# Where the expert weights are split and the routing norm is measured: in the second cross-attention instead of the expert phase

## The diff under test

The nine experts' weights are loaded and split in the cross-attention, four of the 27 parts a batch: loads at step 60, high halves on ScalarE at 83, low halves on VectorE at 98, and stores of both halves to DRAM at 100. The staging tiles lie in columns of linear weights that earlier stages used. The expert phase loads the halves ready-made, the shared expert's in one transfer and the eight others behind it. For the first seven batches VectorE also takes the statistics of the routing norm in the cross-attention, and GpSimd their power; the eighth batch's are taken in the expert phase as before. The tables of the routing and of the shared expert are the same.

```diff
+EARLY = 7
+def routing_norm(nc, es, r):
+    r.mo_mv = es.enter_context(nc.sbuf_tensor("nx_mv", [P, EARLY, NJ, 2], F32))
+    r.mo_rstd = es.enter_context(nc.sbuf_tensor("nx_rstd", [P, EARLY, NJ], F32))
...
+        r.halves = nc.dram_tensor("mo_halves", (E_ + 1, P, 2, 3, NW), F16, kind="Internal").ap()
...
-          "OUT": (85, 85), "RES": (78, 85), "BIAS": 80}
+          "OUT": (85, 85), "RES": (78, 85), "BIAS": 80, "MSTAT": 94, "MRSTD": 90}
+WEIGHTS = {"LOAD": 60, "HIGH": 83, "LOW": 98, "STORE": 100}
+NU, NUNITS = 4, 27
...
+            def load_weights(u):
+                s, n = divmod(u, 3)
+                if u >= NU:
+                    sp.wait_ge(w_low, u - NU + 1)
+                sp.dma_start(wstage[u % NU].rearrange("p (c n) -> p c n", c=NI if n == 2 else NC),
+                             d[("m_gate", "m_up", "m_down")[n]][s].rearrange("(c p) n -> p c n", p=P)).then_inc(w_loaded[u % NU], 16)
+            def store_weights(u):
+                s, n = divmod(u, 3)
+                sp.wait_ge(w_low, u + 1)
+                for q in range(2):
+                    sp.dma_start(r.halves[s][:, q, n, :], whalf[u % NU][q]).then_inc(w_stored[u % NU], 16)
...
+                        pool.tensor_tensor(r.mo_rstd[:, b, :], mvar[:], norm.power[:], ALU.pow).then_inc(mo_rstd, 1)
...
+            def high_weights(u):
+                act.wait_ge(w_loaded[u % NU], 16 * (u // NU + 1))
...
+                act.activation(whalf[u % NU][0], wstage[u % NU], ACT.Copy, scale=WS).then_inc(w_high, 1)
...
+            def routing_statistics(b):
+                ve.wait_ge(x_ready, b + 1)
+                for j in range(NJ):
+                    ve.bn_stats(mstats[:, j, :], r.X[:, b * BT + j * D:b * BT + (j + 1) * D]).then_inc(mo_step, 1)
...
+                for i in range(NJ):
+                    ve.bn_aggr(r.mo_mv[:, b, i, :], mstats[:, i, :]).then_inc(mo_step, 1)
...
+            def low_weights(u):
+                ve.wait_ge(w_high, u + 1)
+                ve.scalar_tensor_tensor(out=whalf[u % NU][1], in0=wstage[u % NU], scalar=WS, in1=whalf[u % NU][0],
+                                        op0=ALU.mult, op1=ALU.subtract).then_inc(w_low, 1)
...
-SPLIT = {"LOAD": (-105, -83, -71), "WHI": (-58, -42, -34), "WLO": (-42, -28, -19)}
-SPLIT_PERIOD = 35
...
-            for t in range(START, END):
-                for s, n in due(t, "LOAD"):
-                    load_weights(s, n)
-
+            sp.dma_start(sh[:].rearrange("p q n w -> p (q n w)"), r.halves[0].rearrange("p q n w -> p (q n w)")).then_inc(sh_in, 16)
+            for e in range(E):
+                sp.dma_start(wall[:, e * EW:(e + 1) * EW], r.halves[e + 1].rearrange("p q n w -> p (q n w)")).then_inc(wall_in, 16)
             sp.wait_ge(consts, 1)
             sp.dma_start(xs[PAD:PAD + P, :], padt[:]).then_inc(padded, 16)
             sp.wait_ge(tail_ready, 1)
...
                 for b, _ in due(t, "RSTD"):
-                    norm.pool(pool, b)
+                    if b >= EARLY:
+                        norm.pool(pool, b - EARLY)
...
             def apply(b):
-                norm.apply(ve, r, b, (lambda: ve.wait_ge(hi_ready, b)) if b else None)
+                if b >= EARLY:
+                    ve.wait_ge(norm.rstd_ready, b - EARLY + 1)
+                if b:
+                    ve.wait_ge(hi_ready, b)
+                for j in range(NJ):
+                    mean, rstd = (r.mo_mv[:, b, j, 0:1], r.mo_rstd[:, b, j:j + 1]) if b < EARLY else (norm.mv[:, j, 0:1], norm.rstd[:, j:j + 1])
...
                 for b, _ in due(t, "STAT"):
-                    norm.statistics(ve, r, b)
+                    if b >= EARLY:
+                        statistics(b)
...
-                for s, n in due(t, "WLO"):
-                    split(s, n)
...
                 if n == 0:
-                    pe.wait_ge(w_lo, 2)
+                    pe.wait_ge(sh_in, 16)
                     pe.wait_ge(xt_ready, 2)
...
-            pe.wait_ge(w_lo, 3 * (E + 1))
+            pe.wait_ge(wall_in, 16 * E)
```

More of the change, by code:

```diff
@@ L1012, in build @@
         r.x1_keys = nc.dram_tensor("x1_keys", (P, B, NP_, P), F16, kind="Internal").ap()
+        r.halves = nc.dram_tensor("mo_halves", (E_ + 1, P, 2, 3, NW), F16, kind="Internal").ap()
         r.x1_queries = nc.dram_tensor("x1_queries", (2, 2, P, NC, T), F16, kind="Internal").ap()
+        routing_norm(nc, es, r)
         with ExitStack() as es1:
@@ L1691, in cross1_phase @@
                              "out_read", "x_ready"))
+        w_loaded, w_stored = [sem(f"w_loaded{i}") for i in range(NU)], [sem(f"w_stored{i}") for i in range(NU)]
+        w_high, w_low = sem("w_high"), sem("w_low")
+        more = [sb(f"whalf{i}", [P, 2, NW], F16) for i in range(2)]
+        context = ctx32[:].rearrange("p c n -> p (c n)").bitcast(F16).rearrange("p (q w) -> p q w", q=2)
+        wstage = [w[:, c, 0:2 * NW].bitcast(F32) for w in (r.wh, r.wl) for c in range(2)]
+        whalf = [[t[:, q, :] for q in range(2)] for t in more + [context]] + [[t[:].rearrange("p c n -> p (c n)") for t in (ctxh, ctxl)]]
+        mstats, mvar = sb("mstats", [P, NJ, 6]), sb("mvar", [P, NJ])
+        mo_step, mo_var, mo_rstd = sem("mo_step"), sem("mo_var"), sem("mo_rstd")
         place, K = CROSS1, CROSS1_PERIOD
@@ L1705, in due, with weights_due @@
                     if rest == 0 and (AHEAD if kind in FRONT else 0) <= b < nb]
+        def weights_due(t, kind):
+            n, rest = divmod(t - WEIGHTS[kind], K)
+            return range(NU * n, min(NU * (n + 1), NUNITS)) if rest == 0 and n >= 0 else []
         PE_ORDER = ("MAIN", "MAX", "XT", "Q", "MT", "AV", "TO", "YT", "OUT")
@@ L1781, in _ @@
                         stack(b)
+                for u in weights_due(t, "STORE"):
+                    store_weights(u)
+                for u in weights_due(t, "LOAD"):
+                    load_weights(u)
+            for i in range(NU):
+                sp.wait_ge(w_stored[i], 32 * len(range(i, NUNITS, NU)))
+            sp.wait_ge(mo_rstd, EARLY)
         @block.gpsimd
@@ L1842, in _ @@
                     add_bias(b)
+                for b, _ in due(t, "MRSTD"):
+                    if b < EARLY:
+                        pool.wait_ge(mo_var, b + 1)
+                        pool.tensor_tensor(r.mo_rstd[:, b, :], mvar[:], norm.power[:], ALU.pow).then_inc(mo_rstd, 1)
         @block.scalar
@@ L1885, in turned_y @@
                 act.activation(yhl[:, :, c, :], banks(r, bank["YT", b, c]).bitcast(F16).rearrange("p (q t) -> p q t", q=2), ACT.Copy).then_inc(yh_ready, 1)
+            def high_weights(u):
+                act.wait_ge(w_loaded[u % NU], 16 * (u // NU + 1))
+                if u >= NU:
+                    act.wait_ge(w_stored[u % NU], 32 * (u // NU))
+                elif u >= 2:
+                    act.wait_ge(vps_done, 1)
+                act.activation(whalf[u % NU][0], wstage[u % NU], ACT.Copy, scale=WS).then_inc(w_high, 1)
             act.wait_ge(w_in, 16 * 4)
@@ L1901, in _ @@
                     turned_y(b, c)
+                for u in weights_due(t, "HIGH"):
+                    high_weights(u)
         @block.vector
@@ L1947, in residual @@
                 ve.scalar_tensor_tensor(out=x, in0=banks(r, bank["OUT", b, half]), scalar=1.0 / WS, in1=x, op0=ALU.mult, op1=ALU.add).then_inc(out_read, 1)
+            def routing_statistics(b):
+                ve.wait_ge(x_ready, b + 1)
+                for j in range(NJ):
+                    ve.bn_stats(mstats[:, j, :], r.X[:, b * BT + j * D:b * BT + (j + 1) * D]).then_inc(mo_step, 1)
+                ve.wait_ge(mo_step, 2 * NJ * b + NJ)
+                ve.memset(norm.pad[:], 0.0)
+                for i in range(NJ):
+                    ve.bn_aggr(r.mo_mv[:, b, i, :], mstats[:, i, :]).then_inc(mo_step, 1)
+                ve.wait_ge(mo_step, 2 * NJ * (b + 1))
+                if b:
+                    ve.wait_ge(mo_rstd, b)
+                ve.tensor_scalar(mvar[:], r.mo_mv[:, b, :, 1], LN_EPS, None, ALU.add).then_inc(mo_var, 1)
             ve.memset(qs[:, 0].rearrange("p i t -> p (i t)").bitcast(F32), 0.0).then_inc(cleared[0], 1)
@@ L1981, in _ @@
                     statistics(b, j)
+                for b, _ in due(t, "MSTAT"):
+                    if b < EARLY:
+                        routing_statistics(b)
                 for b, _ in due(t, "APPLY"):
                     apply(b)
+                for u in weights_due(t, "LOW"):
+                    low_weights(u)
         @block.tensor
@@ L2130, in experts_phase @@
         sh = sb("sh", [P, 2, 3, NW], F16)
-        stage = sb("stage", [P, 3, NW])
         xw = sb("xw", [P, 3, NJ, 2 * ROW], F16)
@@ L2165, in experts_phase @@
         yb = wall[:, 0:8 * 4 * BT].bitcast(F32).rearrange("p (b k c) -> p b k c", k=2, c=BT)
-        (rw_in, bias_in, w_hi, w_lo, rw_hi, rw_lo, consts, made) = (
-            sem(n) for n in ("rw_in", "bias_in", "w_hi", "w_lo", "rw_hi", "rw_lo", "consts", "made"))
-        w_in = [sem(f"w_in{n}") for n in range(3)]
```

(34 more changed lines are left out.)

## The program it belongs to

```python
x = x + _L1_xattn_ref(_layernorm(x), ctx_1024, ctx_1024, ...)   # 16 heads of 16, 64 keys a batch
x = x + _L1_ffn_ref(_layernorm(x), ...)

def _layernorm(x, eps=1e-05):
    return (x - mean(x)) / sqrt(var(x) + eps)

def _L1_ffn_ref(x, sg_w, su_w, sd_w, router_w, routing_bias, wg, wu, wd):    # 8 experts, 2 a token, inner size 512
    xt = x.reshape(-1, 256)
    shared = silu(xt @ sg_w.T) * (xt @ su_w.T) @ sd_w.T
    probs = sigmoid(xt @ router_w.T + routing_bias)
    topk_p, topk_idx = top_k(probs, 2)
    topk_p = topk_p / sum(topk_p)
    ...                                   # w: the two shares of each token, zero elsewhere
    h = silu(einsum('th,eih->tei', xt, wg)) * einsum('th,eih->tei', xt, wu)
    routed = einsum('te,teh->th', w, einsum('tei,ehi->teh', h, wd))
    return shared + routed
```

## The kernel as it stood

| | |
|---|---|
| median of 3 runs | 2101.02 us (2096.52 to 2107.84) |
| the profiled execution's own time | 2100.66 us |
| its span | 2098.6 us |
| busy TensorE / VectorE / ScalarE / GpSimd | 1635.3 / 1292.7 / 1060.7 / 979.1 us |
| granted clock of TensorE over the span | 0.891 |
| second cross-attention | to about 1575 us |
| expert phase, from its first transfer | from 1575.67 us |

### Its profile

One profiled execution on the slowest core, in us unless ns is written; L12 is line 12 of the kernel. 1 busy time (PEld: TensorE's weight loads), 2 busy tenths in 40 slices (PEclk: granted clock), 3 DMA queues, 4 the chain that ended last, 5 costly groups with the idle time before them and its releaser, 6 DMA issues. The chain is left out here.

```text
span 2098.6 us, 34511 instructions
## 1 busy us (share of the span) xinstructions
PE 1635.3 (78%) x11482; PEld 807.2 (38%) x11498; DVE 1292.7 (62%) x3528; ACT 1060.7 (51%) x1463; POOL 979.1 (47%) x987
## 2 busy tenths in 40 slices
PE   4888888888778888267777776467765877899996
PEld 2222222222245456123333333344432444465664
DVE  2667777777158898246666665454527874455555
ACT  2367766666546698135555555245535652233331
POOL 3144545541347740446777776345524872222222
PEclk8589999999879999668888888689986988999999
DMA  5432343330040000333333330222214433677766
GB/s 104 66 58 51 53 64 67 62 51 2 1 129 1 1 1 1 54 52 52 52 52 52 52 52 14 73 47 54 58 23 150 135 132 92 130 139 141 136 127 256
DMA packets 228031, 148.80 MB, mean 71 GB/s; under 512 B 144796, under 2 KB 212508, under 8 KB 227708
## 3 DMA queue, kind: packets, MB, share of 16 engines
q1 hardware_dynamic: 211156, 127.78, 31.1%
q0 software_dynamic: 6480, 18.23, 2.5%
q10 hardware_dynamic: 10224, 0.59, 0.4%
HBM read 69.94 MB, written 47.55 MB: 56 GB/s over the span
## 5 line engine op out<-in xcount | busy, mean ns | idle before, releaser
L653 ACT ACTIVATE at_pexp<-ps 128x1024 f32<-128x1024 f32 (+3 forms) x480 | 385.4, 825 | 198.9 <-PE ps L890 197.8
L714 DVE TENSOR_REDUCE at_mx<-ps 128x1 f32<-128x512 f32 x512 | 324.1, 684 | 139.7 <-PE ps L897 137.7
L897 PE MATMUL ps<-at_ks,at_qs 48*128 48x512 f16 (+3 forms) x1024 | 288.0, 356 | 91.5 <-DVE at_mx L714 42.3
L890 PE MATMUL ps<-at_qs,at_ks 50*128 50x512 f16 (+4 forms) x1024 | 248.6, 340 | 28.8 <-DMA at_qs<-at_mhl 22.8
L950 PE MATMUL ps<-at_pexp,at_vaug 128*32 128x512 f32 (+4 forms) x2048 | 222.6, 528 | 15.1 <-issue 11.5
L161 PE MATMUL ps<-mo_wall,mo_xw 128*128 x852 | 197.5, 382 | 12.5 <-DMA mo_xw<-mo_xs 10.1
L2322 POOL DMA_INDIRECT mo_yd<-mo_xn,mo_idu x71 | 68.1, 959 | 240.1 <-DVE mo_xn L2583 232.7
L716 DVE CUSTOM_DVE_ANT_0 at_junk<-ps,at_lmask 128x192 bf16<-128x192 f32 x384 | 115.3, 352 | 78.7 <-PE ps L897 78.0
L897 PEld LDWEIGHTS ps<-at_ks,at_qs 48*128 48x128 f16 x1024 | 75.2, 97 | 205.5 <-DVE at_mx L714 121.7
L890 PEld LDWEIGHTS ps<-at_qs,at_ks 50*128 50x128 f16 x1024 | 69.9, 97 | 175.0 <-issue 87.9
L161 PEld LDWEIGHTS ps<-mo_wall,mo_xw 128*128 128x128 f16 x852 | 82.9, 98 | 103.1 <-issue 18.9
(11 more groups left out here) (392 smaller groups left out, 3653.4 us busy)
## 6 DMA issues: line engine op xcount, KB each, us to landing
at_qs<-at_scratch SPq DMA_DIRECT2D x96, 128.0 KB, 6.7
at_ks<-at_scratch SPq DMA_DIRECT2D x96, 128.0 KB, 7.3
at_scratch<-at_qkh SPq DMA_DIRECT2D x64, 128.0 KB, 1.8
at_scratch<-at_qkl SPq DMA_DIRECT2D x64, 128.0 KB, 1.8
mo_wall<-mo_yd SPq DMA_DIRECT2D x16, 512.0 KB, 10.9
x_qs<-x_queries SPq DMA_DIRECT2D x48, 128.0 KB
mo_stage<-in_m_gate SPq DMA_DIRECT2D x9, 512.0 KB, 3.5
mo_stage<-in_m_up SPq DMA_DIRECT2D x9, 512.0 KB, 3.6
```

What stands on the lines that cost most here:

```text
L653: last = act.activation(columns(pexp[:, U % 2, hh], at, n, stride, width), columns(banks(r, ST[S % 2], 2), at, n, stride, width), ACT.Exp, ...
L714: last = ve.reduce_max(out, score, AX.X)
L890: return nc.tensor.matmul(banks(r, ST[(b * K + k) % 2], 2)[:, piece.at:piece.at + piece.n], ks[rows, b % 2, h // 2, piece.idx * P:(piece.i ...
L897: return nc.tensor.matmul(banks(r, MX[i % 2])[:, piece.at:piece.at + piece.n], qs[rows, (n // 2) % 2, h // 2, piece.idx * P:(piece.idx + 1 ...
```

## Timing with the edit

Slower: a run takes 0.67% more time than it did.

The changed kernel takes 2116.05 us (median of 11 runs, 2103.54 to 2123.38) beside 2102.13 us for the kernel before (11 runs): a ratio of 1.0067, 95% interval 1.0048 to 1.0086, so slower by about 14 us. The profiled execution's span is 2115.1 us, that of before 2098.6.

What follows compares the result with a forecast made beforehand. VectorE was taken to hold the routing stage, with TensorE and GpSimd holding it after the change. 2101 - 13 (middle) - 10 (first normalization) - 8 (clearing) + 3 (cross-attention) = 2073 us, range 2042 to 2100.

Steps and rivals of the forecast that it cites:

- the price in the cross-attention: In the cross-attention: added splits and statistics fit, but some wait gets longer, 0.4 us a batch, 3 us in all.
- The first normalization of the expert phase: Start of the routing stage: with mean and rstd ready it starts near 1578.5 instead of 1588.33 us, saving 10 us.
- The middle: From the first scattering to the tables, some 125 us: a quarter of VectorE's 52 us comes back, 13 us.
- The clearing of the regions' ends: End of the routing stage: with the queue free of weight loads, the clearing overlaps the tables, saving 8 us.
- The rival named for the slower side: Splits and 28 MB of transfers cost each of seven cross-attention batches 6 us, only 18 us return: 2125 us; chance 0.09.

## Afterwards

### Why the prediction was wrong

The forecast was 2073 us, faster; the kernel came out at 2116.05 against 2102.13, slower by 0.67%. The main cause is one step: the price in the cross-attention was put at 3 us, and it was 44 (the stage grew from 226.9 to 270.8 us).

That step looked at the engines' busy shares, found that the added work fits, and put the wait that "gets longer" at 0.4 us a batch, a figure with no row behind it. (It also took a batch for about 30 us; before the change two batches lay 25 to 26 us apart.) As time the work did fit: with the low halves replaced by maxima of the same length on VectorE and the statistics left in the expert phase, the cross-attention took 225.6 us, with all the transfers and nearly all the added work in it, and the kernel 2075.99 us, 0.9899 of the time before. What the busy shares cannot show is what the new work stands beside and in front of:

- Beside: a batch's four low halves follow the normalization on VectorE, just when GpSimd casts the normalized rows. The cast took 5.37 us in place of 1.04, and TensorE waited 47.4 us in all for these rows, 2.4 before. With the maxima in their place, and the statistics still early, the casts took 1.04 us and the stage 19.5 us less.
- In front: the routing statistics and the power that turns their variance into 1/sqrt stand ahead of the next batch's power and normalization, 6.8 us from its first statistics in place of 3.8. Without them the stage took 17.4 us less, with the cast still long. With the same statistics moved behind the normalization it took 8.9 us less.

Both lie on the path from one batch's residual to the next batch's products. Without either the stage is back at its old length; with both it costs 45 us by these runs. The granted clock fell with it, from 0.91 to 0.77 and 0.83 in stretches of 40 us, where TensorE stood waiting; the stage's products kept TensorE busy 164 us in place of 157. As an estimate from these runs, some 20 of the 45 us are the cast's, 18 the statistics' and 7 the slower clock's, which came with the waiting.

The trace of the kernel before held a sign of the first. In the routing, where the low halves were made then, GpSimd's power on 128x4 numbers took 1.92 to 2.04 us in the five batches where a low half had started just before it, and 1.04 in the other three.

The other steps:

- The first normalization of the expert phase was to start 10 us earlier. It starts 3.6 us behind the phase's first transfer (1634.69 - 1631.06) where it was 12.7 (1588.33 - 1575.67): 9 us.
- The middle, from the first scattering to the count for the tables, was to give 13 us, "only a quarter" of VectorE's 52. It gave 23: 124.5 us (1603.9 to 1728.4) became 101.2 (1650.6 to 1751.8). So that work did hold the stage, and TensorE had more room than its busy share suggested: 35.5 of 40 us at a clock of 0.96 in the middle of it, after 30.1 at 0.91. That it was VectorE's time that held it is not shown: the splits left ScalarE too, and the powers GpSimd.
- The clearing of the regions' ends was to overlap the making of the block tables, 8 us: from the count to the first block's product 26.1 us became 17.0, 9 us.
- Together the expert phase got 38.9 us shorter (31 were forecast); the two steps at its ends held, the one in the middle was low.
- The rival named for the slower side, 2125 us, came near by luck: its 42 us for the attention have the right size, but it put them down to transfers and splits in front of the maxima, the exponentials and the row transfers, and had the middle of the routing give nothing. The row transfers cost TensorE 3.1 us in all, less than before, and with neither cause present, but every transfer, 10.5 for 10.4 before.

So the change moved 39 us out of the expert phase and put 44 into the cross-attention. The two traces' stages add up to +5 us and the medians say +14; the difference lies within the 18 us by which the stages ahead of the change, the same code, moved between profiled executions, and the 8 us by which the changed expert phase did, and is not explained further. The maxima differ from the low halves in their inputs and in what they write, so that run alone does not say which of the two holds the cast; a pair of lines from the kernel before, in the last section, speaks for the inputs.

### What to carry to other kernels

Moving work into an engine's idle time is free only if what it stands beside and in front of is free too: write down, for the slots it goes to, which instruction of another engine runs then, and whose input the next instruction on the same engine makes. Between VectorE and GpSimd look at the pair: here VectorE passes over two tensors in SBUF, the memory that holds the tiles, started just before a GpSimd cast on the path, cost the path nearly their whole length (5.37 us for 1.04). An operation that takes longer in one place of a trace than in another, as GpSimd's power did in the routing, is the sign to look for; the profile shows such time as busy, not as a wait. Placing small statistics behind the instruction that the next batch waits for is worth trying before the work is given up: it took this kernel from 1.0067 to 0.9985 of the time before. Keeping the passes away from the cast was tried in one way only, by an added wait, and took it to 1.0011.

### What the runs showed of the hardware

The cast was held not for one low half but for all four: it began 0.15 us after the first one and ended 0.89 us after the last, 5.37 us in all, so nearly all of its own 1.04 us came behind them. VectorE's passes overlap by some 0.08 us in the trace, each starting before the one ahead has ended (1456.48 for an end at 1456.56), and the cast did not get in between.

By these traces it is what the pass reads that holds GpSimd, and not that it writes. In an earlier stage of the kernel before, the same operation on VectorE had one of its two inputs in SBUF and one in `ps` (PSUM, where TensorE's products land) and wrote 128x1024 numbers to SBUF; a cast of the same shape, started 0.05 us behind it, kept its 1.04 us:

```profile
633.25 1.21 DVE L1374 SCALAR_TENSOR_TENSOR X<-ps,X 128x1024 f32<-128x1024 f32 x1
```

```profile
633.30 1.04 POOL L1163 CAST x_xsplit<-x_xn 128x1024 f16<-128x1024 f32 x1 [3.00 <-PE ps L1518]
```

The eight powers in the routing of the kernel before divide in the same way: 1.92 to 2.04 us in the five that started behind a low half, with both inputs in SBUF, and 1.04 in the three that started while the same operation ran with one input in `ps`.

```profile
L155 POOL TENSOR_TENSOR mo_rstd<-mo_var,mo_power x8: 1040/1926/2037, 1586.4 to 1698.3; 128x4 f32<-128x4 f32 x8
```

One of the five stood behind two low halves back to back (1593.90 to 1596.25), began at 1594.08 and took 1.92 us, so it was held by the first alone; why the power got in and the cast did not is open. Nor are two inputs the only case: in the earlier stage a VectorE pass over one tensor of 128x2048 f32 numbers (1.22 us from 671.02) held a cast that began at 671.58 to 1.55 us.

It works the other way too: with the statistics moved behind, a VectorE operation on 128x4 numbers took 1.35 us where it took 0.17, and ended at 1484.19, when GpSimd's subtraction beside it did (1482.05 + 2.12 = 1484.17):

```profile
1482.84 1.35 DVE L2017 TENSOR_SCALAR x_mvar<-nx_mv 128x4 f32<-128x4 f32 x1
```
